# Attention restaged: score pairs on row halves of TensorE, values in column groups, one static period of steps over five batches

## The diff under test

Score and value matmuls are issued for two units at a time. In a pair of units, one score matmul contracts over partitions 0 to 63 and the other over 64 to 127 (four heads each, and the block diagonal keys shrink from 8 heads to 4). In the value product the operands trade places: 32 columns of values are the weights, the transposed probabilities are streamed, and each of four heads writes 32 partitions of PSUM of its own. The result is transposed, so ScalarE copies it to SBUF and TensorE transposes it back (`out_copy`, `back`) before it is normalised. The probabilities' transposes go back into the bank that held the scores, so four banks serve two pairs. The nested stages and the loop are replaced by one list of steps, written out for every period, in which the steps belong to five batches; routing comes two periods after a batch's scores, and its scatter is cut into 8 sends that reach into the third. In the diff, unchanged steps that only have new names and places are left out.

```diff
 RSQRT_SEED = float(0x5F3759DF)
 
 U = 12
-VW = HD + 1
+W = U // 2
+RG = 32
+NRG = P // RG
+KG = 64
+GH = KG // HD
+HB = H // NRG
+SENDS = 8
 
 SLOTS = NT * P
...
 def unit_shape(u):
 
-    return (0, 4 * u, 4, P) if u < 4 else (1, 2 * (u - 4), 2, S)
+    return (0, 4, P) if u < 4 else (1, 2, S)
+
+
+def unit_place(u):
+
+    if u < 4:
+        return u // 2, u % 2, 0
+    return (u - 4) // 4, u % 2, (u - 4) // 2 % 2
...
-        kbd = sb("kbd", [P, 2, G, S])
-        v1 = sb("v1", [P, 2, NT, VW])
-        neg_max = sb("neg_max", [P, 2, 4])
-        probs = sb("probs", [P, 2, 512])
-        pT = sb("pT", [P, 2, 512])
+        kbd = sb("kbd", [P, 2, GH, S])
+        v1 = sb("v1", [P, 2, NT, RG])
+        neg_max = sb("neg_max", [P, 4, 4])
+        probs = sb("probs", [P, 4, 512])
+        pT = sb("pT", [P, 4, 512])
+        oT = sb("oT", [P, NT, 512])
         rden = sb("rden", [P, H])
         attn = sb("attn", [P, NT, D])
...
-        psA = ctx.enter_context(nc.psum_tensor("psA", [P, 512], F32))
-        psB = ctx.enter_context(nc.psum_tensor("psB", [P, 512], F32))
-        psC = ctx.enter_context(nc.psum_tensor("psC", [P, 512], F32))
+        psM = [ctx.enter_context(nc.psum_tensor(f"psM{i}", [P, 512], F32)) for i in range(3)]
         psO = ctx.enter_context(nc.psum_tensor("psO", [P, 512], F32))
-        psS = [ctx.enter_context(nc.psum_tensor(f"psS{i}", [P, 512], F32)) for i in range(2)]
-        psT = [ctx.enter_context(nc.psum_tensor(f"psT{i}", [P, 512], F32)) for i in range(2)]
-        psX, psG, psY = [psA, psB], psS, [psT, [psC, psO]]
+        psS = [ctx.enter_context(nc.psum_tensor(f"psS{i}", [P, 512], F32)) for i in range(4)]
+        psX, psG, psY = psM[0:2], psS[0:2], [psS[2:4], [psM[2], psO]]
 
 
...
+                       load_x=nothing, load_xb=nothing, store=nothing, clear=nothing):
+
+            def do(step, b, *which, first=0):
+                if first <= b < B:
+                    step(b, *which)
+
+            for p in range(-1, B + 3):
+                do(load_xb, p)
+                do(scores, p, 0)
+                do(keep_even, p - 1, 5)
+                do(x_norm, p + 1, first=2)
+                do(scores, p, 1)
+                do(peak, p, 0)
+                do(row_norm, p - 2)
+                do(send, p - 3, 2)
+                do(peak, p, 1)
+                do(x_turn, p + 1)
+                do(load_x, p + 3, first=2)
+                do(normal, p - 1, 0)
+                do(expo, p, 0)
+                do(weigh, p - 1, 4)
+                do(peak, p, 2)
+                do(weigh, p - 1, 5)
+                do(x_copy, p + 1)
+                do(peak, p, 3)
+                do(row_turn, p - 2)
+                do(expo, p, 1)
+                do(x_moments, p + 2, first=2)
+                do(qkv, p + 1, 0)
+                do(out_copy, p - 1, 1)
+                do(turn, p, 0)
+                do(rotate, p + 1, 0)
+                do(row_copy, p - 2)
+                do(expo, p, 2)
+                do(qkv, p + 1, 1)
+                do(keep_even, p, 0)
+                do(rotary_sum, p + 1, 0)
+                do(logits, p - 2, 0)
+                do(expo, p, 3)
...
+                do(weigh, p, 0)
...
+                do(out_copy, p, 0)
...
+                do(back, p, 0)
...
+                do(root, p - 1, 2, first=-1)
+                do(keep_odd, p, 5)
...
+            def send(b, part):
+                t, par = part * NT // SENDS, b % 2
+                pool.wait_ge(slots_ready, b + 1)
+
+                pool.sem_inc(pool_go, 1)
+                each = NT * TOPK // SENDS
+                for k in range(part * each % TOPK, part * each % TOPK + each):
+                    nc.gpsimd.indirect_dma_start(
+                        rows, bass.IndirectOffsetOnAxis(ap=slot_ix[:, par, t, k:k + 1], axis=0),
+                        row_sb[:, par, t, :], None).then_inc(sent[par][t], 16)
+
+            run_phase1(rotary_sum=rotary_sum, bias=bias, send=send)
...
-            def score(i, h, par, u):
-                n, (t, h0, nh, nk) = i * U + u, unit_shape(u)
+            def expo(b, u):
+                n, (t, nh, nk) = b * U + u, unit_shape(u)
                 act.wait_ge(max_ready, n + 1)
 
-                wait(act, pT_in, n - 1)
+                wait(act, pT_in, n // 2 - 1)
                 for k in range(nh):
-                    last = nc.scalar.activation(probs[:, u % 2, k * nk:(k + 1) * nk],
-                                                psS[u % 2][:, k * nk:(k + 1) * nk], ACT.Exp,
-                                                bias=neg_max[:, u % 2, k:k + 1])
+                    last = nc.scalar.activation(probs[:, u % 4, k * nk:(k + 1) * nk], psS[u % 4][:, k * nk:(k + 1) * nk],
+                                                ACT.Exp, bias=neg_max[:, u % 4, k:k + 1])
                 last.then_inc(probs_ready, 1)
 
-            def turn(i, h, par, u):
-                if u % 2 == 1:
-                    n = i * U + u
-                    act.wait_ge(pT_in, n + 1)
-
-                    wait(act, pv_done, n - 1)
-                    nc.scalar.copy(pT[:, 1, :], psT[1][:]).then_inc(pT_act, 1)
+            def keep_odd(b, w):
+                n, u = b * W + w, 2 * w + 1
+                act.wait_ge(pT_in, n + 1)
+
+                wait(act, pv_done, n - 1)
+                nc.scalar.copy(pT[:, u % 4, :], psS[u % 4][:]).then_inc(pT_act, 1)
+
+            def out_copy(b, t):
+                act.wait_ge(pv_done, b * W + (W if t else 2))
+
+                wait(act, back_in, (b - 1) * NT + t + 1)
+                nc.scalar.copy(oT[:, t, :], psO[:]).then_inc(oT_ready, 1)
 
...
+            def k_copy(b):
+                act.wait_ge(kT_in, b + 1)
+
+                wait(act, scores_ready, (b - 1) * W)
+                for g in range(GH):
+                    last = nc.scalar.mul(kbd[:, b % 2, g, :], psM[2][:, 0:S], head_mask[:, g:g + 1])
+                last.then_inc(kbd_ready, 1)
...
+            def peak(b, u):
+                n, (t, nh, nk) = b * U + u, unit_shape(u)
+                dve.wait_ge(scores_ready, n // 2 + 1)
+
+                wait(dve, probs_ready, n - 3)
+                v.reduce_max(neg_max[:, u % 4, 0:nh], psS[u % 4][:].rearrange("p (h k) -> p h k", h=nh),
                              AX.X, negate=True).then_inc(max_ready, 1)
...
+            def keep_even(b, w):
+                n, u = b * W + w, 2 * w
+                dve.wait_ge(pT_in, n + 1)
+
+                wait(dve, pv_done, n - 1)
+                v.tensor_copy(pT[:, u % 4, :], psS[u % 4][:]).then_inc(pT_dve, 1)
+
+            def normal(b, t):
+                dve.wait_ge(back_in, b * NT + t + 1)
+
+                wait(dve, attnT_in, b)
+                heads = psM[2][:].rearrange("p (h w) -> p h w", w=RG)
+                v.reciprocal(rden[:].unsqueeze(2), heads[:, :, HD:HD + 1])
+                dve.drain()
+                v.tensor_tensor(attn[:, t, :].rearrange("p (h w) -> p h w", w=HD), heads[:, :, 0:HD],
+                                rden[:].unsqueeze(2).to_broadcast([P, H, HD]), ALU.mult).then_inc(attn_ready, 1)
+
...
+            def scores(b, w):
+                n, units = b * W + w, (2 * w, 2 * w + 1)
+                t, nh, nk = unit_shape(units[0])
+                if w == 0:
+                    pe.wait_ge(qT_ready, b + 1)
+                    pe.wait_ge(kbd_ready, b + 1)
+
+                wait(pe, pT_dve, n - 1)
+                wait(pe, pT_act, n - 1)
+                for u in units:
+                    c, half, pair = unit_place(u)
+                    r = slice(half * KG, (half + 1) * KG)
+                    mm(psS[u % 4][:].rearrange("p (h k) -> p h k", h=nh), qT[r, b % 2, c, t * P:(t + 1) * P],
+                       kbd[r, b % 2, 2 * pair:2 * pair + nh, 0:nk], start=True, stop=False)
+
+                for u in units:
+                    last = mm(psS[u % 4][:].rearrange("p (h k) -> p h k", h=nh)[:, :, nk - P:nk], ident_bf[:],
+                              mask_bf[:, 0:nh, :], start=False, stop=True)
+                last.then_inc(scores_ready, 1)
+
+            def turn(b, w):
...
+            def turn(b, w):
+                n = b * W + w
+                if n == B * W - 1:
+                    pe.wait_ge(pT_dve, n)
                     keep_warm(2 * WARM_STEP)
+                for u in (2 * w, 2 * w + 1):
+                    pe.wait_ge(probs_ready, b * U + u + 1)
+
+                    for k in range(4):
+                        to = k % 2 * 2 + k // 2
+                        last = tp(psS[u % 4][:, to * P:(to + 1) * P], probs[:, u % 4, k * P:(k + 1) * P], ident)
                 last.then_inc(pT_in, 1)
 
+            def weigh(b, w):
+                n, units = b * W + w, (2 * w, 2 * w + 1)
+                pe.wait_ge(pT_dve, n + 1)
+                pe.wait_ge(pT_act, n + 1)
+                if w == 0:
+                    pe.wait_ge(v_ready, b * NT + NT)
+                if w in (0, 2):
+
+                    wait(pe, oT_ready, b * NT + (w == 2))
```

(278 more changed lines are left out.)

324 lines of the change are left out of this document (75 added, 249 removed).

## The program it belongs to

```python
x = x + attn(layernorm(x))          # x: (8 batches, 256 tokens, 256)
x = x + ffn(layernorm(x))

def attn(hs):                       # 16 heads of 16, one shared key/value head of 16
    q = hs @ w_q.T
    k, v = split(hs @ w_kv.T, 2)
    q, k = rotary_xpos(q * 16**-0.5), rotary_xpos(k * 16**-0.5)
    a = einsum('bnih,bjh->bnij', q, k)
    a = softmax(where(causal, -max, a))
    return einsum('bnij,bjd->bind', a, v) @ w_proj.T + b_proj

def ffn(x):                         # 64 experts, intermediate 128, each token to its top 8
    probs = softmax(x @ router_weight.T)
    top_v, top_i = top_k(probs, 8)
    for w_gu, w_d, c in experts:    # c: the token's weight for this expert, or 0
        gate, up = split(x @ w_gu.T, 2)
        acc += c[:, None] * (silu(gate) * up @ w_d.T)
```

## Baseline

| what | value |
|---|---|
| time, median of 3 runs | 717.05 us (711.58 to 727.45) |
| span of the profiled execution | 717.5 us |
| TensorE matmuls busy | 585.2 us, 82% |
| TensorE weight loads busy | 443.8 us, 62% |
| VectorE busy | 285.4 us, 40% |
| ScalarE busy | 285.8 us, 40% |
| GpSimd busy | 395.0 us, 55% |

### Its profile

The page is one execution under the profiler, slowest core; times in us unless marked ns, Lnnn a source line. Parts: engine busy times, 40 slices in busy tenths (PEclk is TensorE's granted clock), DMA queues, the critical chain, the costliest instruction groups (busy, mean ns, idle before and its releaser), DMA issues.

```text
span 717.5 us, 13017 instructions
## 1 busy us (share of the span) xinstructions
PE 585.2 (82%) x3245; PEld 443.8 (62%) x3245; DVE 285.4 (40%) x910; ACT 285.8 (40%) x711; POOL 395.0 (55%) x336
## 2 busy tenths in 40 slices
PE   6899999999999999895279897879788798676800
PEld 3577776767676766673158776757666586455600
DVE  3365656565747565644103222232232233132400
ACT  2564747464655645432014343334333243122200
POOL 1110172736364542626627787787878878765630
PEclk9999999999999987987589999999999999899965
DMA  9911446363727270603767999999999999999867
GB/s 296 335 28 54 138 154 187 140 200 110 227 101 222 93 232 37 214 30 139 271 193 139 245 264 237 278 242 265 241 259 262 241 279 240 245 264 231 199 100 162
DMA packets 93368, 139.77 MB, mean 195 GB/s; under 512 B 9489, under 2 KB 77329, under 8 KB 92817
## 3 DMA queue, kind: packets, MB, share of 16 engines
q1 hardware_dynamic: 62416, 88.12, 39.1%
q0 software_dynamic: 28752, 45.30, 31.0%
q10 hardware_dynamic: 2160, 5.90, 2.3%
HBM read 70.08 MB, written 73.40 MB: 200 GB/s over the span
## 4 chain that ended last, share of the span: by engine, by line
PE 36%; DMA 23%; issue 14%; POOL 10%; DVE 9%; DVEq 3%; ACT 2%; SPq 1%; POOLq 1%; ACTq 0%
DMA acc<-y,xt 9%; PE psS L834 8%; PE psO L862 7%; DMA xt<-rows 7%; POOL acc L462 5%; DMA out_dram<-y,xt 5%; PE psT L848 4%; PE psS L957 3%; PE psC L903 2%; DVE neg_max L615 2%; POOL rows L443 2%; POOL out_dram L462 2%; DMA out_dram<-acc 2%; PE psC L821 1%; PE psS L813 1%
## 5 line engine op out<-in xcount | busy, mean ns | idle before, releaser
L462 POOL DMA_INDIRECT acc<-y,xt x114 | 177.3, 1555 | 58.2 <-issue 28.6
L443 POOL DMA_INDIRECT rows<-row_sb,slot_ix x128 | 123.5, 965 | 116.3 <-DVE slot_ix L742 69.2
L957 PE MATMUL psS<-xtT,w_sb 128*128 128x256 f32 (+1 forms) x712 | 156.9, 366 | 0.7 <-issue 0.3
L497 ACT ACTIVATE probs<-psS,neg_max 128x128 f32<-128x128 f32 (+1 forms) x256 | 90.4, 421 | 115.3 <-DVE neg_max L615 112.4
L957 PEld LDWEIGHTS psS<-xtT,w_sb 128*128 128x128 f32 x712 | 123.2, 202 | 14.8 <-issue 3.1
L834 PE MATMUL psS<-kbd,qT 128*128 128x512 f32 x192 | 105.7, 633 | 2.2 <-ACT kbd L539 2.2
L792 DVE TENSOR_TENSOR hid<-gate,psS 128x256 f32<-128x256 f32 (+1 forms) x89 | 34.1, 383 | 181.9 <-ACT gate L586 177.9
L615 DVE TENSOR_REDUCE neg_max<-psS 128x2 f32<-128x512 f32 (+1 forms) x96 | 66.3, 691 | 76.2 <-PE psS L837 75.4
L862 PEld LDWEIGHTS psO<-v,pT 128*128 128x128 f32 x768 | 94.9, 195 | 1.2 <-issue 0.5
L862 PE MATMUL psO<-v,pT 128*128 128x17 f32 x768 | 95.2, 257 | 0.2 <-DVE attn L634 0.2
L848 PEld LDWEIGHTS psT<-consts_sb,probs 128*128 128x128 f32 x384 | 45.9, 144 | 49.3 <-ACT probs L497 26.2
(11 more groups left out here) (133 smaller groups left out, 677.4 us busy)
## 6 DMA issues: line engine op xcount, KB each, us to landing
w_sb<-wexpert SPq DMA_DIRECT2D x74, 384.0 KB, 5.3
rows<-zeros SPq DMA_DIRECT2D x64, 321.0 KB
xt<-rows SPq DMA_DIRECT2D x64, 321.0 KB, 4.4
w_sb<-wexpert ACTq DMA_DIRECT2D x15, 384.0 KB, 5.3
acc<-zeros SPq DMA_DIRECT2D x18, 256.0 KB
out_dram<-acc POOLq DMA_DIRECT2D x4, 1024.0 KB, 9.5
xt<-rows SPq DMA_DIRECT2D x25, 160.5 KB, 4.2
x_sb<-x SPq DMA_DIRECT2D x8, 256.0 KB, 3.3
```

Source lines behind the costliest of these rows:

```text
L443: nc.gpsimd.indirect_dma_start(rows, bass.IndirectOffsetOnAxis(ap=slot_ix[:, par, t, k:k + 1], axis=0), row_sb[:, par, t, :], None).then_i ...
L462: nc.gpsimd.indirect_dma_start(acc[ACC_OF[j]], bass.IndirectOffsetOnAxis(ap=xt[:, j, a, ID:ID + 1].bitcast(U32), axis=0), y[:, j, a, :], N ...
L497: last = nc.scalar.activation(probs[:, u % 2, k * nk:(k + 1) * nk], psS[u % 2][:, k * nk:(k + 1) * nk], ACT.Exp, bias=neg_max[:, u % 2, k: ...
L957: last = mm(psG[j % 2][:, gu * SLOTS:gu * SLOTS + nsub * P], w_sb[:, j, c * 2 * F + gu * F:c * 2 * F + (gu + 1) * F], xtT[:, j % 2, c, 0:n ...
```

## Timing with the edit

New time over old: 0.954, so faster.

The changed kernel takes 684.25 us (median of 4 runs, 680.52 to 686.47) against 720.25 us for the kernel before in the same comparison: a ratio of 0.954, 95% interval 0.950 to 0.958. The profiled spans are 681.5 and 717.5 us.

What follows compares the result with a forecast made beforehand. The prediction took TensorE to pace the first phase, with matmuls busy 38.09 of 40 us. Eight batches 7 us shorter save 57 us, the drain returns 7, the second phase is untouched: 717 - 57 + 7 = 667 us, range 640 to 700.

Steps and rivals of the forecast that it cites:

- TensorE's saving: First phase, score and value matmuls: halves and column groups overlap incompletely, saving some 9 of 11.5 us, leaving about 29 us a batch.
- The waits of the new order: First phase: with waits of the fixed order, including turns of the banks, a period of 31 us, 7 us less.
- The drain: End of the first phase: deeper staging gives back some 7 us, where the last batch's chain is alone.
- The sum: Whole kernel: 57 us gained over eight batches, 7 lost in the drain, second phase untouched: 717 - 57 + 7 = 667 us.
- The strongest way to a slower kernel: First phase: groups do not overlap, values cost 11.3 us, period 41 us, about 748 us; slower given 0.09.

## Looking back

### Why the prediction was right in direction and range, and too hopeful by 17 us

The prediction was 667 us, 640 to 700; the kernel takes 684.25 us against 720.25 before. The main cause of the gain is that TensorE, which was busy for 35.6 of a period's 37.3 us before, has about 10 us less to do per batch. The main cause of its smallness is a wait that the new order brought in: the write of the token number on VectorE waits 7.7 to 8.4 us in each of four periods for the scatter of two batches before (33.6 us with a short one in the drain), and TensorE stands behind it. Moving that write alone brought the kernel from 684.25 to 650.35 us.

- **TensorE's saving: right.** The step was that row halves and column groups run side by side, though not perfectly, and save some 9 of a possible 11.5 us a batch. Measured: a pair of score matmuls takes 1.06 us instead of 1.88, the values of four units 1.0 us instead of 3.24; in a period without the wait TensorE is busy 25.5 us, so 10.1 less than before. That this is the gain was shown by taking it back in a kernel without the wait: a full-height matmul between the two halves cost 58.3 us, 40 of them as 5 us in every settled period and most of the rest in two stretches at a low granted clock; the old value product cost 40.9 us, at granted clocks of 0.90 to 0.95. Each is one run, and the two add up to more than the 71 us by which the kernel without the wait beats the one before, so they are not independent shares. The Trainium skill, TensorE: Matmul & The Clock Gate, Part 3: Packing small matmuls — row/col tiling, says that matmuls placed on different tiles of the array run concurrently; the trace agrees for the two row halves, for one alone takes the same 1.06 us as both.

- **The waits of the new order: missed.** The step was a period of 31 us for all eight batches, from TensorE's work and some waits on four banks. The bank waits are small: with the token number written later the period is 28.4 us. But as changed, only the first three periods are short (22.4 to 26.6 us), and from the fourth on a period is 37.3 to 37.7 us, no shorter than before. That the seven periods average 32.0 us, near the 31 expected, is luck: none of them is near it. The prediction went by busy times and never asked when the scatter would be done. The change spreads a batch's 16 scatter transfers over two periods, with GpSimd's sums for the next batch between them, so the last transfer is issued 2.1 us after VectorE wants that half of the row buffer again. Moving only the write of the token number and its wait, some 20 us later, brought 684.25 down to 650.35 us: the stall was worth 33.9 us.

- **What lengthens that wait: not foreseen.** The change also issues a batch's eight zero fills, 2.6 MB, in one burst right before the last transfer. With the burst at the start of the period that transfer landed 2.80 us after its issue instead of 5.51, and the kernel took 673.15 us: 11.1 of the 33.9 us. The Trainium skill, DMA: Bandwidth & Descriptors, Queues, rings and completion order, says that each DMA engine takes turns between the queues that have work, packet by packet; the faster landing without the burst agrees, though no run here shows the turns themselves.

- **The drain: wrong sign.** Seven us were put on the last batch, whose chain runs alone at the end of a deeper staging. From its first scores to the second phase's first matmul the kernel before took 87.6 us (280.50 to 368.13) and the kernel after 83.5 (244.28 to 327.79). What the deeper staging may cost there does not show in this sum, and no run separates it.

- **The sum.** Expected: 57 us from the periods, 7 back in the drain, 50 in all (from a period of 38.1 us before; by its start times it is 37.3). Measured from the traces: 29.5 us from the first three periods, 5.2 from the four others (all of it from the one that took 43.6 us before), 1.5 in the start and 4.1 in the drain, so 40.3, of which the second phase took back 4.3 in these two executions: 36.0 us. The miss is in the periods with the stall, and part of it was offset by luck: the periods gave 34.7 us where 57 were counted, but the drain gave 4.1 where a loss of 7 was, and 6.1 of the 34.7 come from the one period before that ran at a granted clock of 0.84. The range held because the first three periods gained 7 to 11 us each, where 7 were counted.

- **The strongest way to a slower kernel** was that halves and groups would not overlap. They do: a pair of score matmuls takes 1.06 us, the time of one half alone, and the values of four units take 1.0 us instead of 3.24.

### What to carry to other kernels

When work is cut from the engine that sets the pace, follow every buffer that another queue still reads: with the period shorter and the scatter later, a 0.17 us write that had never waited cost 33.9 us of the kernel. A wait on an in-order engine costs what stands behind it, so put the last writer of a shared buffer as late as its own reader allows, and keep bulk transfers out of the moments in which a small one is waited for. Before trusting a period made of busy times, write beside each double buffer when its last reader ends and when its next writer comes.

### What the runs showed of the hardware

A score matmul on 64 rows took 1.06 us alone, more than the 0.86 to 0.94 us of one over all 128 rows before, so here a half-height matmul without a partner is a loss. After 8.2 us of idle TensorE the next pair of scores took 2.01 us instead of 1.06, at a granted clock of 0.50; over the period that follows (131.73 to 169.05 us), which has a wait of its own, it was 0.86 on the mean. With a full-height matmul between the two halves of every pair, the granted clock stood at 0.60 from 20 to 37 us although TensorE was busy for 16.05 of these 17 us; why it fell there was not tried.
